# Gated cross-attention with a routed MLP on one core: the two parts of the MLP cut at six groups and two, four slots to a drain step, scatters one to a slot and sends in pairs

## The chip, the core and the metric

The kernel runs on one core of a Trainium2 chip. The core has five engines, each with its own in-order queue: TensorE (PE; its weight loads are listed as PEld), VectorE (DVE), ScalarE (ACT), GpSimd (POOL) and SyncE (SP, which here only issues DMAs). They wait for each other through semaphores. The metric is the device time of one execution in microseconds (us): 433.74 us for the kernel before, the median of 3 runs (433.06 to 433.84).

## The reference

32 sequences of 128 tokens and 128 features pass a gated cross-attention block and then a mixture of eight experts, of which each token takes two.

```python
x = x + tanh(g_xattn) * xattn(ctx, layernorm(x), mask, mask, ...)   # 8 heads of 16
# then, on the new x:
xf    = layernorm(x)
probs = softmax(xf @ router_w.T)                  # 8 experts
topv, topi = top_k(probs, 2); topv /= topv.sum() + 1e-9
h = gelu(einsum('td,edh->teh', xf, w1))           # hidden size 512
y = einsum('teh,ehd->ted', h, w2)
out = x + tanh(g_ffn) * einsum('te,ted->td', one_hot(topi) * topv, y)
```

The reference computes all experts for all tokens. The kernel computes only the two chosen ones, so it has to sort 8192 picks by expert.

## The kernel before, in words

**Attention steps.** The 32 sequences form eight groups of four. Time is cut into steps (g, k): in step (g, k) every engine does its share of whatever is due. A group G passes attention in g = G to G + 2; its output projection comes at g = G + 3 (`LAG_OUT`), its routing at g = G + 4 (`LAG_ROUTE`), its places among the picks at g = G + 5 (`LAG_SEND`). So there are 13 x 4 = 52 steps (`DRAINED` = 13), of which the last carry ever less attention.

**Scatter.** Once the position of each pick is known (`posi`, L893), POOL writes the normalised rows of the group into an HBM tensor `rows`, sorted by expert: eight indirect DMAs a group (L569), three at k = 1, three at k = 2, two at k = 3. Ahead of each batch stands a tiny POOL operation, `settled()` (L592), which carries the waits.

**Plan.** The picks of an expert fill whole slots of 128 rows. When all groups of a part are placed, PE sums the picks (L1225, L1229), and DVE computes in 16 dependent steps (`plan`, L895 to 948) which expert and which rows each slot has. After the third of these, SP writes eight rows of padding (`pad`, L464), after the last, and once the padding and the scatters of the part's last two groups have landed, SP loads slots (`load`, L477).

**Slots.** A slot n is a pipeline: PE transposes slot n (L1257), multiplies slot n - 2 by w1 (L1266) and slot n - 4 by w2 (L1277); DVE copies the weights of the slot's expert (`w1c`, L1054) and scales the result (`yo`, L1062); ACT copies the transposed rows (L708) and does the Gelu (L714); POOL sends slot n - 4 by one indirect DMA (L602) into the HBM tensor `picked`, again with a `settled()` ahead of each. Twelve buffers (`RING`) hold the rows and results of slots. There are 78 slots in two parts: with `GROUPS_A` = 5 the first part has 47 slots (five groups), the second 31 (three groups).

**Mixing.** The first 40 steps (up to (9, 3)) run alone. Each of the last 12 steps, from (10, 0), is followed by `PER` = 3 slots; the other slots follow without steps. The first plan stands at step (9, 1) on DVE, the second in four pieces from slot 33. While slots of the first part run, groups 5, 6 and 7 are still routed and scattered.

**End.** SP reads `picked` back group by group (`gather`, L484), DVE adds the two picks of each token to x (`add`, L1068) and ACT's queue stores the result (`store`, L698). For the groups of the first part this lies beside the last slots, for those of the second part it comes after the last send.

Everything above is written out in program order; no scheduler moves it. Loops are unrolled except the middle of SP's loads.

Of the kernel before, what the change touches and what calls it, by code (L numbers as in the profile page):

```python
# [8 lines left out]
I32 = mybir.dt.int32  # L9
# [5 lines left out]
BATCH = 32  # L15
T = 128
D = 128
# [27 lines left out]

GROUPS_A = 5
PARTS = (range(0, GROUPS_A), range(GROUPS_A, GROUPS))
# [26 lines left out]
KQ = 4  # L74
PER = 3
PLAN_AT = PER * (GROUP * (DRAINED - TAIL) - 1)
ADD_FROM = SLOTS_A + 11


def each_step(body):  # L80

    for g in range(TAIL):
        for k in range(GROUP):
            body(g, k)


def each_slot(step, slot):

    j = 0
    for g in range(TAIL, DRAINED):  # L90
        for k in range(GROUP):
            step(g, k)
            for j in range(j, j + PER):
                slot(j)
            j += 1
    for j in range(j, SLOTS + LAG_DOWN):
        slot(j)


# [15 lines left out]
def outbox(G):  # L115


    return G % 2, G // 2
# [14 lines left out]
def gated_cross_attention_moe(nc, x, ctxT, mask, weights, vectors, w1, w2, ident_c, tables_c,  # L133
                              integers_c, rows, picked, out):
    with ExitStack() as stack:
# [377 lines left out]
        def _(pool):  # L513
# [5 lines left out]
            def step(g, k):  # L519
# [39 lines left out]
                G = group(g, LAG_SEND)  # L559
                if SENDS[k] and G is not None:  # L560

                    i = outbox(G)[0]
                    pool.wait_ge(s_pos, POS * G + POS)
                    pool.wait_ge(s_rt, ROUTE * G + ROUTE)
                    pool.wait_ge(s_xr, 2 * G + 2)
                    settled()
                    for t in SENDS[k]:
                        pick, b = divmod(t, GROUP)
                        nc.gpsimd.indirect_dma_start(  # L569
                            out=rows, out_offset=bass.IndirectOffsetOnAxis(  # L570
                                ap=posi[:, i, pick, b:b + 1], axis=0),
                            in_=xr[:, i, pick, b, :], in_offset=None).then_inc(s_send[i], 16)
                G = group(g, 0)
                if k == 3 and G is not None:
                    if isinstance(g, int) and g == 0:
                        pool.wait_ge(s_setup, 3)
                        pool.wait_ge(s_tables, 32)
                    pool.wait_ge(s_xn, GROUP * G + GROUP)
                    nc.gpsimd.tensor_tensor(  # L579
                        xs[:, bass.ds(GROUP * G, GROUP), :], xs[:, bass.ds(GROUP * G, GROUP), :],  # L580
                        bout_g[:, :].unsqueeze(1).broadcast_to([128, GROUP, D]),
                        ALU.add).then_inc(s_xb, 1)

            bound = pool.to_reg(PICKS - 1)
# [9 lines left out]

            def slot(j):
                j = slot_of(j, LAG_DOWN)
                if j is not None:
                    r = j % RING
# [3 lines left out]
                    nc.gpsimd.indirect_dma_start(  # L602
                        out=picked, out_offset=bass.IndirectOffsetOnAxis(
                            ap=xg[:, r, D + 1:D + 2].bitcast(I32), axis=0),
                        in_=yo[:, r, :], in_offset=None, bounds_check=bound,
                        oob_is_err=False).then_inc(f_send[r], 16)

# [117 lines left out]
        def _(dve):  # L725
# [227 lines left out]
            def step(g, k):  # L953
# [12 lines left out]
                if n is not None:  # L966
# [9 lines left out]
                        o3[:, :, 0:HD], rsum[:, r, :].unsqueeze(2).broadcast_to([128, HEADS, HD]),  # L976
                        ALU.mult).then_inc(s_on, 1)
                if k == 3 and group(g, LAG_ROUTE) is not None:
                    parts[1]()
# [45 lines left out]
                if k == 2 and G is not None:  # L1025
                    parts[:] = routing(G)
                    parts[0]()
                if (g, k) == (TAIL - 1, 1):
                    counted, spread, passed, placed_slots = plan(0)
                    counted()  # L1030
                    spread()
                    passed()
                    placed_slots()
                    nc.vector.memset(before[:, :], 0.0).then_inc(s_reset, 1)
                if (g, k) == (DRAINED - 1, 3):
                    second_plan[:] = plan(1)
# [9 lines left out]
            def slot(n):  # L1046
                if 0 <= n - PLAN_AT < 4:
                    second_plan[n - PLAN_AT]()
                j = slot_of(n, 0)
# [33 lines left out]
        def _(pe):  # L1083
# [8 lines left out]
            def step(g, k):  # L1092
# [129 lines left out]
                if (g, k) == (TAIL - 1, 1):  # L1222
# [107 lines left out]
```

## Time and profile before

| | us |
|---|---|
| median of 3 runs | 433.74 |
| the profiled execution | 432.94 |
| its span, first to last instruction | 431.1 |
| first step of the plan on DVE | 220.42 |
| first transpose of a slot on PE | 236.47 |
| last send of POOL ends | 418.43 |

The span is what the rows of the profile cover; the profiled execution takes 1.84 us more than its span. Busy shares over the whole span (PE 84%, POOL 62%, DVE 53%, ACT 42%) are means over three stages: attention up to some 213 us, a stretch without slots up to 236.47 us, and the slots. A number in brackets at the end of a row is the time the engine sat idle before it, with what ended that wait.

### The profile page before, as it was taken

The page shows a single profiled execution, that of the slowest core. Times are in us where ns is not written, and L with a number is a line of the kernel's source. Part 1 is how long each engine was busy: PE and PEld are TensorE (multiplying, and loading weights), DVE is VectorE, ACT ScalarE, POOL GpSimd, SP SyncE. Part 2 cuts the span into 40 slices and gives each one's busy share as a digit, 9 for nine tenths or more (in the row PEclk, how much of TensorE's full clock was granted, in tenths as well). Part 3 has the DMA queues.
Part 4 walks back from the last instruction along what each step waited for, and adds up shares of the span by engine and source line. Part 5 has one row for each costly group of instructions (what it writes and reads, how often), then busy time and mean ns, then how long its engine had stood idle before and what let it go on. Part 6 is the DMA issues. An engine that isn't in the chain of part 4 may idle for free.

```text
span 431.1 us, 9993 instructions
## 1 busy us (share of the span) xinstructions
PE 364.2 (84%) x3067; PEld 301.1 (70%) x3067; DVE 227.2 (53%) x884; ACT 182.3 (42%) x428; POOL 268.5 (62%) x355
## 2 busy tenths in 40 slices
PE   0699999999998999999844969949985999999950
PEld 0566666776675766666532969939985999999950
DVE  1434345667868787776775444243235433465313
ACT  2144554545455455455322624433322444444410
POOL 2436355454488787868753385776776766787660
PEclk9889999999999999999885899988988999999995
DMA  7203440202014111291112221222222323855107
GB/s 223 63 26 122 124 123 25 63 26 70 28 41 99 43 39 34 69 280 29 37 52 79 65 72 54 69 57 58 66 61 76 102 72 100 247 143 136 36 13 220
DMA packets 44323, 36.04 MB, mean 84 GB/s; under 512 B 5426, under 2 KB 40151, under 8 KB 44272
## 3 DMA queue, kind: packets, MB, share of 16 engines
q1 hardware_dynamic: 35504, 24.83, 21.6%
q0 software_dynamic: 4544, 8.47, 5.8%
q10 hardware_dynamic: 4224, 2.10, 1.7%
q8 instruction: 27, 0.44, 0.4%
q14 instruction: 24, 0.20, 0.1%
HBM read 22.82 MB, written 13.47 MB: 84 GB/s over the span
## 4 chain that ended last, share of the span: by engine, by line
PE 52%; POOL 17%; issue 17%; DVE 6%; DMA 3%; another core or an unknown queue 2%; SPq 1%; ACT 0%; POOLq 0%; DVEq 0%
PE ps_ts L1266 11%; PE ps_o L1277 8%; PE ps_proj L1277 8%; PE ps_st L1266 5%; POOL rows L569 5%; POOL qblk L548 4%; POOL kblk L543 3%; PE ps_st L1106 3%; PE ps_st L1109 3%; POOL xs L579 2%; PE ps_proj L1153 1%; PE ps_ts L1123 1%; DMA maskn<-mask 1%; PE ps_o L1197 1%
## 5 line engine op out<-in xcount | busy, mean ns | idle before, releaser
L602 POOL DMA_INDIRECT picked<-yo,xg x78 | 78.6, 1008 | 13.0 <-POOL pscratch L592 8.7
L569 POOL DMA_INDIRECT rows<-xr,posi x64 | 64.1, 1001 | 16.1 <-issue 16.1
L543 POOL TENSOR_TENSOR kblk<-kT,headcol 128x512 fp32r<-128x512 f32 x32 | 33.3, 1042 | 52.1 <-ACT kT L649 51.9
L1266 PE MATMUL ps_ts<-xt,w1c 128*128 128x128 f32 x416 | 58.5, 286 | 0.9 <-issue 0.9
L961 DVE TENSOR_REDUCE rowmax<-ps_ts 128x8 fp32r<-128x1024 f32 x32 | 39.1, 1221 | 37.9 <-PE ps_ts L1127 37.9
L1266 PEld LDWEIGHTS ps_ts<-xt,w1c 128*128 128x128 f32 x416 | 53.9, 203 | 1.1 <-issue 1.1
L592 POOL TENSOR_TENSOR pscratch<-minus_half 1x1 f32<-1x1 f32 x102 | 26.4, 259 | 44.7 <-DVE yo L1062 33.5
L1109 PEld LDWEIGHTS ps_st<-negident,rowmax 128*128 128x128 f32 x256 | 31.0, 190 | 25.7 <-issue 25.7
L1277 PE MATMUL ps_o<-w2s,probT 128*128 x312 | 43.7, 284 | 6.0 <-issue 4.3
L636 ACT ACTIVATE probT<-ps_st,pencol 128x1024 f32<-128x1024 f32 x32 | 35.6, 1114 | 29.5 <-PE ps_st L1109 26.9
L714 ACT ACTIVATE probT<-ps_ts 128x512 f32<-128x512 f32 x52 | 31.1, 597 | 35.3 <-PE ps_ts L1266 23.4
L1277 PEld LDWEIGHTS ps_o<-w2s,probT 128*128 128x128 f32 x312 | 39.9, 200 | 5.9 <-issue 5.9
L1062 DVE TENSOR_SCALAR yo<-ps_o,xg 128x128 f32<-128x128 f32 x39 | 13.7, 350 | 53.8 <-PE ps_o L1277 21.3
L1277 PE MATMUL ps_proj<-w2s,probT 128*128 x312 | 41.9, 278 | 0.0
L1277 PEld LDWEIGHTS ps_proj<-w2s,probT 128*128 128x128 f32 x312 | 39.0, 196 | 0.0
L1106 PE MATMUL ps_st<-qblk,kT 64*128 64x512 f32 x128 | 38.0, 671 | 0.0
L1054 DVE COPY w1c<-w1s 128x512 f32 x78 | 33.4, 431 | 5.9 <-issue 4.3
L1109 PE MATMUL ps_st<-negident,rowmax 128*128 128x128 f32 x256 | 35.5, 281 | 0.0
L548 POOL TENSOR_TENSOR qblk<-qT,headcol 128x512 f32<-128x512 f32 x32 | 33.3, 1040 | 2.5 <-DVE qT L991 2.5
L1062 DVE TENSOR_SCALAR yo<-ps_proj,xg 128x128 f32<-128x128 f32 x39 | 13.7, 350 | 40.1 <-PE ps_proj L1277 21.4
L649 ACT ACTIVATE kT<-ps_proj,wts 128x128 f32<-128x128 f32 x32 | 11.8, 368 | 48.9 <-PE ps_proj L1159 47.6
L1266 PE MATMUL ps_st<-xt,w1c 128*128 128x128 f32 x208 | 28.9, 282 | 0.9 <-issue 0.8
(144 smaller groups left out, 675.9 us busy)
## 6 DMA issues: line engine op xcount, KB each, us to landing
xg<-rows SPq DMA_DIRECT2D x78, 65.0 KB
ctxs<-ctxT SPq DMA_DIRECT2D x32, 128.0 KB, 2.1
xs<-x SPq DMA_DIRECT2D x8, 256.0 KB
w1s<-w SPq DMA_DIRECT2D x4, 512.0 KB, 4.2
w2s<-w SPq DMA_DIRECT2D x8, 256.0 KB
maskbc<-picked SPq DMA_DIRECT2D x4, 512.0 KB
out<-xs ACTq DMA_DIRECT2D x8, 256.0 KB
maskbc<-mask SPq DMA_DIRECT2D x6, 256.0 KB
```

The source lines that it names most:

```text
L543: nc.gpsimd.tensor_tensor(kblk[:, r, :, :], kT[:, r, :].unsqueeze(1).broadcast_to([128, HALF, T]), headcol[:, :].unsqueeze(2).broadcast_to ...
L548: nc.gpsimd.tensor_tensor(qblk[:, r, :, :], qT[:, r, :].unsqueeze(1).broadcast_to([128, HALF, T]), headcol[:, :].unsqueeze(2).broadcast_to ...
L569: nc.gpsimd.indirect_dma_start(out=rows, out_offset=bass.IndirectOffsetOnAxis(ap=posi[:, i, pick, b:b + 1], axis=0), in_=xr[:, i, pick, b, ...
L602: nc.gpsimd.indirect_dma_start(out=picked, out_offset=bass.IndirectOffsetOnAxis(ap=xg[:, r, D + 1:D + 2].bitcast(I32), axis=0), in_=yo[:, ...
L636: nc.scalar.activation(probT[:, r, :, :].rearrange("p (i a) t -> p i (a t)", a=2), ps_st[:, :].rearrange("p (i c) -> p i c", c=2 * T), ACT ...
L714: nc.scalar.activation(hid[:, j % DEEP, :, :], heads(ps_score[j % DEEP][:, :]), ACT.Gelu).then_inc(f_gelu, 1)
L961: nc.vector.tensor_reduce(rowmax[:, (k - LAG_SCORE) % KQ, :], ps_ts[:, :].rearrange("p (h s) -> p h s", h=HEADS), AX.X, ALU.max).then_inc( ...
L1054: nc.vector.tensor_copy(w1c[:, j % DEEP, :], w1s[:, turn["experts"][j % REGS], :].rearrange("p o h -> p (o h)")).then_inc(f_w1, 1)
L1106: nc.tensor.matmul(ps_st[:, 512 * h:512 * (h + 1)], kT[rows_of, r, :], qblk[rows_of, r, :, :], start=True, stop=False)
L1109: last = nc.tensor.matmul(ps_st[:, h * T:(h + 1) * T], rowmax[:, r, h:h + 1].broadcast_to([128, 128]), negident[:, :], start=False, stop=h ...
L1266: last = nc.tensor.matmul(ps_score[j % DEEP][:, c * 128:(c + 1) * 128], w1c[:, j % DEEP, c * 128:(c + 1) * 128], xt[:, j % XRING, :], star ...
L1277: last = nc.tensor.matmul(ps_y[j % 2][:, 0:D], hid[:, j % DEEP, c, :], w2s[:, e, c, :].rearrange("p o d -> p (o d)"), start=(c == 0), stop ...
```

## The change

- The parts are cut at six groups and two: 55 slots in the first part, 23 in the second. The sum is 78 as before.
- The steps that run alone are now 43, up to (10, 2); the remaining 9 are followed by four slots each (36 mixed slots, as before).
- The first plan moves from the end of step (9, 1) to step (10, 2) on DVE, the PE sum that it waits for from (9, 1) to (10, 1). The second plan's pieces come from slot 28 instead of 33.
- POOL scatters groups 0 to 4 in the same batches of three, three and two, with one `settled()` a group instead of three. Group 5 is scattered in one batch of eight at (10, 1). Groups 6 and 7 are scattered between slots, one DMA a slot, from slots 5 and 21.
- POOL sends two slots at a time, after the second of them, with one `settled()`.
- On PE one wait for the end of attention (`s_on`) moves from ahead of the slots to the second slot's w2 product.

```diff
-GROUPS_A = 5
+GROUPS_A = 6
...
-PER = 3
-PLAN_AT = PER * (GROUP * (DRAINED - TAIL) - 1)
+PER = 4
...
+STEPS = [(g, k) for g in range(DRAINED) for k in range(GROUP)]
+MIXED = STEPS.index((TAIL - 1, 3))
...
+def slot_at(g, k):
+
+    return PER * (STEPS.index((g, k)) - MIXED)
...
-                if SENDS[k] and G is not None:
...
+                if G is not None and G < GROUPS_A:
+                    sends = SENDS[k] if G < GROUPS_A - 1 else range(8) if k == 1 else range(0)
+                    if sends:
+                        scatter(G, sends)
...
+            def scatter(G, sends):
+
+                i = outbox(G)[0]
+                if sends[0] == 0:
+                    pool.wait_ge(s_pos, POS * G + POS)
+                    pool.wait_ge(s_rt, ROUTE * G + ROUTE)
+                    pool.wait_ge(s_xr, 2 * G + 2)
+                    settled()
+                for t in sends:
...
+            def slot(n):
+                j = slot_of(n, LAG_DOWN)
+                if j is not None and j % 2:
                     pool.wait_ge(f_y, j + 1)
-                    wait(pool, f_settled, j)
+                    wait(pool, f_settled, j // 2)
                     settled().then_inc(f_settled, 1)
...
+                    send(j - 1)
+                    send(j)
+                G, t = divmod(n - slot_at(TAIL, 0) - 1, PER * GROUP)
+                if 0 <= G < GROUPS - GROUPS_A and t < 2 * GROUP:
+                    scatter(GROUPS_A + G, (t,))
...
+                if (g, k) == (TAIL - 1, 2):
+                    counted, spread, passed, placed_slots = plan(0)
...
-                if (g, k) == (TAIL - 1, 1):
-                    counted, spread, passed, placed_slots = plan(0)
...
-                if (g, k) == (DRAINED - 1, 2):
+                if (g, k) == (DRAINED - 1, 1):
                     pe.wait_ge(s_pos, POS * GROUPS)
...
-            pe.wait_ge(s_on, BATCH)
...
+                    if j == 1:
+                        pe.wait_ge(s_on, BATCH)
```

On POOL, from the scatters of group 4 to the first sends, this stands in the kernel before (`rows` is a scatter, `picked` a send, `pscratch` is `settled()`, `rs` belongs to the routing of a later group):

```order
L592 TENSOR_TENSOR pscratch<-minus_half 1x1
L569 DMA rows<-xr,posi 39168x130 x3
L533 TENSOR_TENSOR rs<-ve,minus_half 128x4
L592 TENSOR_TENSOR pscratch<-minus_half 1x1
L569 DMA rows<-xr,posi 39168x130 x3
L592 TENSOR_TENSOR pscratch<-minus_half 1x1
L569 DMA rows<-xr,posi 39168x130 x2
L592 TENSOR_TENSOR pscratch<-minus_half 1x1
L569 DMA rows<-xr,posi 39168x130 x3
L592 TENSOR_TENSOR pscratch<-minus_half 1x1
L602 DMA picked<-yo,xg 8192x128
```

And this in the changed kernel, the same place and on to the first pairs (lines have moved: L591 is the scatter, L604 `settled()`, L609 the send):

```order
L591 DMA rows<-xr,posi 39168x130 x3
L539 TENSOR_TENSOR rs<-ve,minus_half 128x4
L591 DMA rows<-xr,posi 39168x130 x5
L604 TENSOR_TENSOR pscratch<-minus_half 1x1
L591 DMA rows<-xr,posi 39168x130 x8
L539 TENSOR_TENSOR rs<-ve,minus_half 128x4
L604 TENSOR_TENSOR pscratch<-minus_half 1x1
L609 DMA picked<-yo,xg 8192x128 x2
L604 TENSOR_TENSOR pscratch<-minus_half 1x1
L591 DMA rows<-xr,posi 39168x130 x2
L604 TENSOR_TENSOR pscratch<-minus_half 1x1
L609 DMA picked<-yo,xg 8192x128 x2
```

The eight scatters of group 5 now stand together and ahead of the slots; behind them sends and scatters alternate by twos.

On DVE the first plan is followed in the kernel before by attention's last normalisations (`on`) and the routing of group 5 (`lmax`):

```order
L942 SCALAR_TENSOR_TENSOR slot_row<-sexp,sgone 128x47
L944 TENSOR_SCALAR slot_exp<-sexp 128x47
L1034 MEMSET before 128x4
L971 RECIPROCAL rsum<-ps_o 128x8
L974 TENSOR_TENSOR on<-ps_o,rsum 128x128
L806 TENSOR_REDUCE lmax<-ps_tail 128x4
L808 TENSOR_TENSOR lcen<-ps_tail,lmax 128x32
```

In the changed kernel it stands behind the positions of group 5 (`posi`) and behind the residual and the statistics of group 7 (`xs` to `ve`):

```order
L908 TENSOR_REDUCE pos<-placed 128x8
L912 CAST posi<-pos 128x8
L1047 TENSOR_TENSOR xs<-ps_tail,xs 128x512
L752 MEMSET scratch 128x1
L759 BN_STATS st<-xs 128x6 x4
L752 MEMSET scratch 128x1
L764 BN_AGGR mv<-st 128x2 x4
L766 TENSOR_SCALAR nm<-mv 128x4
L767 TENSOR_SCALAR ve<-mv 128x4
L929 COPY total<-ps_xT 128x8
L930 TENSOR_TENSOR prow<-total,regions 128x8
```

So attention's end and one more group's routing now run ahead of the plan, and no slot can be loaded until it is done.

## Rows read from the trace of the kernel before

**Rows 1.** The page: the span of the profiled execution.
```profile
span 431.1 us, 9993 instructions
```
**Rows 2.** Engines by stretch: us, busy and count of PE, PEld, DVE, ACT, POOL; clock, DMA.
```profile
236.40:336.20 99.80, 82.02 (x656) 80.43 (x655) 39.02 (x172) 38.78 (x87) 67.33 (x100) 0.90 0.24 66
336.20:414.00 77.80, 77.80 (x700) 77.80 (x699) 34.33 (x91) 35.76 (x81) 55.00 (x83) 1.00 0.41 115
```
**Rows 3.** The same stretches, w1 products (L1266) alone: PE, PEld; eight to a slot.
```profile
236.40:336.20 99.80, 43.97 (x296) 40.72 (x296) 0.90 0.24 66
336.20:414.00 77.80, 43.32 (x328) 39.86 (x328) 1.00 0.41 115
```
**Rows 4.** The first stretch, scatters (L569) alone, on POOL.
```profile
236.40:336.20 99.80, 22.83 (x23) 0.90 0.24 66
```
**Rows 5.** The first stretch, PE's work on attention's tail (tile ps_tail) alone.
```profile
236.40:336.20 99.80, 4.91 (x41) 0.90 0.24 66
```
**Rows 6.** The chain that ended last: start us, us, what.
```profile
283.53 5.54 another core or an unknown queue
```
**Rows 7.** POOL in order of time: one unbroken run, its first and last rows.
```profile
248.73 1.04 POOL L569 DMA_INDIRECT rows<-xr,posi  x1 [0.17 <-issue]
...
256.77 1.25 POOL L569 DMA_INDIRECT rows<-xr,posi  x1 [0.15 <-issue]
258.33 0.96 POOL L569 DMA_INDIRECT rows<-xr,posi  x1 [0.31 <-issue]
```
**Rows 8.** PE and DVE in order of time, beside that run.
```profile
256.55 1.70 PE L1277 MATMUL ps_o<-w2s,probT 128*128 x8
...
256.75 0.42 DVE L1054 COPY w1c<-w1s 128x512 f32 x1
260.52 0.35 DVE L1062 TENSOR_SCALAR yo<-ps_o,xg 128x128 f32<-128x128 f32 x1 [3.36 <-remote]
```
**Rows 9.** DVE in order of time, around the first plan.
```profile
220.42 0.16 DVE L910 COPY total<-ps_xT 128x8 f32<-128x8 f32 x1
...
226.02 0.21 DVE L971 RECIPROCAL rsum<-ps_o 128x8 f32<-128x8 f32 x1
...
233.39 0.18 DVE L874 TENSOR_TENSOR place<-ps_tail,regions 128x32 f32<-128x32 f32 x1
...
240.75 0.69 DVE L1021 TENSOR_TENSOR xs<-ps_tail,xs 128x512 f32<-128x512 f32 x1 [4.26 <-PE ps_tail L1175]
...
242.88 0.16 DVE L748 TENSOR_SCALAR ve<-mv 128x4 f32<-128x4 f32 x1
```
**Rows 10.** PE in order of time, around the first slots.
```profile
236.47 0.42 PE L1257 MATMUL ps_xT<-ident,xg 128*128 128x128 f32 x1
...
237.86 1.93 PE L1266 MATMUL ps_ts<-xt,w1c 128*128 128x128 f32 x8
```
**Rows 11.** SP in order of time: padding and loads, merged.
```profile
221.71 6.67 SPq L467 DMA_DIRECT2D rows<-padrow  x8
232.38 67.85 SPq L482 DMA_DIRECT2D xg<-rows  x31
```
**Rows 12.** The page's DMA issues: KB each, median us from issue to landing.
```profile
ctxs<-ctxT SPq DMA_DIRECT2D x32, 128.0 KB, 2.1
```
**Rows 13.** POOL in order of time: an attention step with scatters.
```profile
157.71 1.04 POOL L548 TENSOR_TENSOR qblk<-qT,headcol 128x512 f32<-128x512 f32 x1 [0.50 <-DVE qT L991]
158.71 0.18 POOL L592 TENSOR_TENSOR pscratch<-minus_half 1x1 f32<-1x1 f32 x1
159.05 1.01 POOL L569 DMA_INDIRECT rows<-xr,posi  x1 [0.16 <-issue]
```
**Rows 14.** POOL, SP and DVE in order of time: the end.
```profile
417.43 1.00 POOL L602 DMA_INDIRECT picked<-yo,xg  x1 [0.16 <-issue]
420.22 0.38 SPq L485 DMA_DIRECT2D kblk<-picked  x1
...
425.48 2.90 DVE L1074 TENSOR_TENSOR xs<-xs,qblk 128x512 f32<-128x512 f32 x4 [0.20 <-DMA qblk<-picked]
```

More of the change, by code:

```diff
@@ L74 @@
 KQ = 4
-PER = 3
-PLAN_AT = PER * (GROUP * (DRAINED - TAIL) - 1)
+PER = 4
 ADD_FROM = SLOTS_A + 11
+STEPS = [(g, k) for g in range(DRAINED) for k in range(GROUP)]
+MIXED = STEPS.index((TAIL - 1, 3))
 def each_step(body):
-    for g in range(TAIL):
-        for k in range(GROUP):
-            body(g, k)
+    for g, k in STEPS[:MIXED]:
+        body(g, k)
 def each_slot(step, slot):
     j = 0
[L90 to L95, printed above, removed]
+    for g, k in STEPS[MIXED:]:
+        step(g, k)
+        for j in range(j, j + PER):
+            slot(j)
+        j += 1
     for j in range(j, SLOTS + LAG_DOWN):
         slot(j)
+def slot_at(g, k):
+    return PER * (STEPS.index((g, k)) - MIXED)
 def sequence(g, k, lag):
@@ L559, in step @@
                 G = group(g, LAG_SEND)
-                if SENDS[k] and G is not None:
[L562 to L572, printed above, removed]
+                if G is not None and G < GROUPS_A:
+                    sends = SENDS[k] if G < GROUPS_A - 1 else range(8) if k == 1 else range(0)
+                    if sends:
+                        scatter(G, sends)
                 G = group(g, 0)
@@ L582, in step @@
                         ALU.add).then_inc(s_xb, 1)
+            def scatter(G, sends):
[6 more added lines that the diff above has]
+                for t in sends:
+                    pick, b = divmod(t, GROUP)
+                    nc.gpsimd.indirect_dma_start(
+                        out=rows, out_offset=bass.IndirectOffsetOnAxis(
+                            ap=posi[:, i, pick, b:b + 1], axis=0),
+                        in_=xr[:, i, pick, b, :], in_offset=None).then_inc(s_send[i], 16)
             bound = pool.to_reg(PICKS - 1)
@@ L593, in settled, with send @@
                                                minus_half[0:1, 0:1], ALU.add)
[L595 to L598, printed above, removed]
+            def send(j):
+                r = j % RING
+                nc.gpsimd.indirect_dma_start(
+                    out=picked, out_offset=bass.IndirectOffsetOnAxis(
+                        ap=xg[:, r, D + 1:D + 2].bitcast(I32), axis=0),
+                    in_=yo[:, r, :], in_offset=None, bounds_check=bound,
+                    oob_is_err=False).then_inc(f_send[r], 16)
+            def slot(n):
+                j = slot_of(n, LAG_DOWN)
+                if j is not None and j % 2:
                     pool.wait_ge(f_y, j + 1)
-                    wait(pool, f_settled, j)
+                    wait(pool, f_settled, j // 2)
                     settled().then_inc(f_settled, 1)
[L602 to L606, printed above, removed]
+                    send(j - 1)
[3 more added lines that the diff above has]
+                    scatter(GROUPS_A + G, (t,))
             each_step(step)
@@ L977, in step @@
                         ALU.mult).then_inc(s_on, 1)
+                if (g, k) == (TAIL - 1, 2):
+                    counted, spread, passed, placed_slots = plan(0)
+                    counted()
+                    spread()
+                    passed()
+                    placed_slots()
+                    nc.vector.memset(before[:, :], 0.0).then_inc(s_reset, 1)
                 if k == 3 and group(g, LAG_ROUTE) is not None:
@@ L1027, in step @@
                     parts[0]()
-                if (g, k) == (TAIL - 1, 1):
-                    counted, spread, passed, placed_slots = plan(0)
[L1030 to L1035, printed above, removed]
+                if (g, k) == (DRAINED - 1, 2):
                     second_plan[:] = plan(1)
@@ L1046, in slot @@
             def slot(n):
-                if 0 <= n - PLAN_AT < 4:
-                    second_plan[n - PLAN_AT]()
+                piece = n - slot_at(DRAINED - 1, 2)
+                if 0 <= piece < 4:
+                    second_plan[piece]()
                 j = slot_of(n, 0)
```

## The prediction, written before the changed kernel ran

> **What bounds the kernel now.** I read the busy times by stretch first, then the chain of waits, then the engines in order of time where the chain leaves PE.
>
> The slots run in two stretches [rows 2]. From 336.2 to 414 us PE is busy for 77.8 of 77.8 us at a granted clock of 1.00, and w1 products stand there for 328 / 8 = 41 slots [rows 3]: 1.90 us a slot, and PE sets it. From 236.4 to 336.2 us, where steps and slots are mixed, 99.8 us hold only 296 / 8 = 37 slots at a clock of 0.90. At 1.90 us these would take 70.2 us. Of the other 29.6 us, 4.9 are PE's work for attention's tail [rows 5]; 24.7 us are lost to waits and the lower clock after them.
>
> What are these waits? The chain names one of 5.54 us that it can put down to no engine [rows 6]. Another lies beside an unbroken run of eight indirect DMAs on POOL, from 248.73 to 259.29 us [rows 7]. In it PE's w2 product stands at 256.55 for 1.70 us, so it is over at 258.25, but the DVE operation that needs it starts at 260.52, after 3.36 us of idling with no known releaser, and about a microsecond after POOL's run has ended [rows 8]. I read this as PE's signals being held back while POOL issues indirect DMAs back to back. The stretch has 23 scatters [rows 4], each beside the sends; 24.7 / 23 = 1.07 us lost for a scatter. In the second stretch, with sends alone and gaps between them, nothing is lost.
>
> The third bound is the stretch without slots: the plan starts at 220.42 [rows 9], the first transpose at 236.47 [rows 10]. All that moves this start moves the end, as PE has 1.90 us of work for every slot behind it.
>
> **The change part by part.** Times are those of the profiled execution: its span is 431.1 us [rows 1] and its time 432.94 us, 0.8 us under the median of 433.74; I add the sum to the median.
>
> *The start of the slots.* In the kernel before, the plan holds DVE from 220.42 to 226.02, 5.60 us, ahead of attention's last normalisations [rows 9]. Without it there, the place of group 5 (`place`, 233.39) comes 5.6 us earlier, at 227.8. But now the plan needs it. Behind `place` come the transposes, the output product of group 7, its residual and its statistics; only then does DVE reach the plan. From `place` to the residual there are now 240.75 - 233.39 = 7.36 us; of these a w1 product of 1.93 us [rows 10] goes, as no slots run yet, and the output product runs at the lower clock, for which I add half of that again: 6.4 us. Residual and statistics take 243.04 - 240.75 = 2.3 us. Unhindered, the plan would start at 227.8 + 6.4 + 2.3 = 236.5.
>
> It is hindered: the eight scatters of group 5 start a microsecond after `place`, and they are such a run, as long as that of rows 7 (10.5 us). The signals of the output product and of the sum fall into its middle. The hold lies between nothing and 6.3 us (to a microsecond after the run); I take the 3.4 us of the nearest row [rows 8]. The plan starts at 239.9.
>
> From the plan's start to the first transpose: the eight padding rows were issued from 221.71 over 6.67 us [rows 11], so the last at 228.38, 7.96 us after the plan's start. The padding lands after some 2.1 us (the only small load with a time to landing, [rows 12]), SP then takes 0.8 us for the first load (a padding row's pitch, 6.67 / 8), which lands after 2.1 us again: 13.0 us. The first transpose comes at 252.9 instead of 236.47: **+16.4 us**, between +13.0 and +19.3. The longer plan (55 slots) lies beside the padding and costs nothing; if SP were faster than that, the bound would be the eight scatters, which end at some 239.5 and have landed by then.
>
> *Carriers in attention.* Two `settled()` fewer for each of groups 0 to 3 while attention still runs; each is 0.18 us and 0.16 us of gap [rows 13]. Eight times 0.34 us is 2.7 us. POOL is nearly without gaps there, but in each round it waits 0.50 us for DVE once [rows 13], which swallows the part ahead of it. I take half: **-1.4 us** (0 to -2.7).
>
> *PE's tail of attention.* Of four batches of group 6 and 7 that stood between slots, two now come before them: half of 4.9 us [rows 5], **-2.5 us**.
>
> *Waits in the mixed slots.* 16 scatters remain instead of 23 (group 5 has left). At 1.07 us each that is 17.2 us instead of 24.7: **-7.5 us**. Does one scatter a slot, with sends in pairs, lower the price of one? POOL's demand in such a stretch: two sends and two scatters in two slots, each 0.96 to 1.04 us with 0.16 to 0.31 us of gap [rows 7], with one carrier of 0.34 us: about 5.2 us against PE's 3.8. So POOL cannot keep up in slots 5 to 12 and 21 to 28, and its runs there are longer than the eight of rows 7. By POOL's surplus alone, 1.4 us in each of eight pairs of slots, 11 us would be left. The bounds are 5.5 us (one wait as in rows 6 stays) and 24.7 (nothing is gained); 17.2 lies between.
>
> *Pairs in the other slots.* Two sends and a carrier are 2.6 us in 3.8 us: POOL has a gap of 1.2 us in every pair. A signal of PE that is held to the end of the second send is needed two slots later, so PE does not see it; the bound below is nothing. Without that cover each of some 20 pairs would cost up to a microsecond.
>
> *The end.* Two groups remain to be gathered after the last send instead of three: two of the six additions go, 2.90 / 4 = 0.73 us each [rows 14], -1.5 us. The last pair is sent after its second slot: the last send, which ends at 418.43 now, is queued behind its partner and a whole pair, for which I take +1.1 us, up to one slot (1.9). Together **-0.4 us**. Six groups, not five, are gathered beside the last 23 slots; DVE, which is busy for 34 of 77.8 us there [rows 2], has room for two more additions (1.5 us if not).
>
> *Nothing* for the wait on `s_on` (attention's end lies 20 us ahead of the slots) and for the second plan, which lies five slots earlier in a part that is eight slots longer; its loads have more time than before.
>
> Sum: 16.4 - 1.4 - 2.5 - 7.5 - 0.4 = **+4.6 us**: the span goes to 435.7, the median to 433.74 + 4.6 = 438.3 us.
>
> A row and a rule: the scatter at 256.77 takes 1.25 us [rows 7], 0.29 more than the next, and a weight copy of DVE stands beside its start [rows 8]. The mean of the 23 is 22.83 / 23 = 0.99 us, so this is an exception. The Trainium skill (SBUF — State Buffer, "SBUF: two separate sides") says that GpSimd and a VectorE operation in a two-port mode, which an fp32 copy within SBUF can be, lock each other out of a shared port pair, so that descriptors cannot be written until the copy ends. By that rule POOL's denser DMAs would meet a copy in every slot; this is the fourth rival, which follows.
>
> **The rivals.**
>
> 1. *The spread dissolves the waits* (faster). If a scatter a slot leaves PE's signals room, only 5.5 us of waits are left: 16.4 - 1.4 - 2.5 - 19.2 - 0.4 = -7.1, 426.6 us. For it: single sends with gaps cost nothing in the second stretch. Against it: 5.2 us of DMAs in 3.8 us of slots leave no gaps. It decides where the mixed slots run under some 2.1 us each.
> 2. *The start is not held* (about level). Without a hold the plan starts at 236.5: +13.0 instead of +16.4, a sum of +1.2, 434.9 us; a little less waiting makes it no change. Against it: rows 7 and 8.
> 3. *The waits stay* (slower still). Longer runs of POOL take back what the missing group gives: 24.7 us stay, a sum of +12.1, 445.8 us. For it: POOL's demand in the scatter slots is 1.4 times PE's.
> 4. *DVE's copies stretch POOL's DMAs.* 16 scatters by 0.29 us, 4.6 us more: +9.2, 442.9 us. Against it: the mean of 0.99 us.
> 5. *Pairs hurt the pure slots.* Twenty pairs by a microsecond: +24.6, 458 us; I see nothing for it but the longer hold.
>
> **How the numbers follow.** Forecast (435 to 443 us) 0.46; rival 1 0.20; rival 2 0.13; rival 3 0.14; rival 4 0.05; rival 5 0.02. The extremes of the bounds give 433.74 + 13.0 - 2.7 - 2.5 - 19.2 - 1.5 = 421 and 433.74 + 19.3 - 2.5 + 1.9 + 1.5 = 454 us. Leaving a tenth on either side, the range is 426 to 448 us; the forecast's own is 435 to 443. What a measurement can tell from no change is 0.2%, 0.9 us. Faster by more: rival 1 and a quarter of rival 2, 0.23. Within it: half of rival 2, 0.07. Slower: 0.70.
>
> **What would show it.** The first transpose at 250 to 256 us shows the start right; under 247 it is wrong. The plan on DVE should start some 12 us after `place` of group 5, with an idle of DVE ahead of the residual of group 7 that no releaser explains. The mixed slots should take about 2.4 us each, with waits of PE in slots 5 to 12 and 21 to 28 and none between; if they take 2.1 or less, rival 1 holds; 2.6 or more, rival 3. The slots behind them should stay at 1.90 us with PE busy throughout; if not, rival 5. Scatters of more than 1.2 us by the dozen would show rival 4. From the last w2 product to the end the time should be that of before within 2 us.

## The result, and the profile after

The changed kernel takes 438.26 us (median of 10 runs, 436.82 to 438.67), the kernel before 433.43 us in the same runs: a ratio of 1.0106, with a 95% interval of 1.0083 to 1.0129, so 4.8 us more. The forecast was +4.6 us. The sum came out, but two of its terms did not, and the experiments below show that the time is lost elsewhere than the prediction says.

The execution profiled took 439.83 us, 1.6 us more than the median, and that of before lies 0.5 us below its own (433.43); so the spans in the table differ by 6.9 us and the medians by 4.8. Its stretches, in the order of [rows 2]: the engines' busy times and counts, TensorE's clock, the DMA share and GB/s. The first holds slots mixed with steps (37 slots, as in the row of before), the second slots alone, the third runs from the last slot's w1 products to the end.

```profile
248.10:343.70 95.60, 83.15 (x635) 79.76 (x636) 33.77 (x127) 34.94 (x82) 53.81 (x68) 0.89 0.24 62
343.70:419.30 75.60, 75.60 (x681) 75.60 (x680) 35.38 (x91) 33.06 (x79) 47.27 (x61) 1.00 0.45 126
419.30:438.00 18.70, 3.73 (x34) 3.54 (x32) 4.17 (x8) 0.60 (x1) 5.84 (x8) 0.69 0.36 108
```

| from the trace, us | before | after | difference | forecast |
|---|---|---|---|---|
| to the first transpose of a slot | 236.4 | 248.1 | +11.7 | +16.4 - 1.4 = +15.0 |
| the 37 mixed slots | 99.8 | 95.6 | -4.2 | -2.5 - 7.5 = -10.0 |
| from there to the end | 94.9 | 94.3 | -0.6 | -0.4 |
| sum (spans 431.1 and 438.0) | | | +6.9 | +4.6 |

*The start.* DVE (first fence), PE, POOL and SP in order of time; start, duration, line and operation, and in brackets the idle time ahead with its releaser. They answer to [rows 9 to 11].

```profile
225.32 0.18 DVE L893 TENSOR_TENSOR place<-ps_tail,regions 128x32 f32<-128x32 f32 x1
...
232.79 0.69 DVE L1047 TENSOR_TENSOR xs<-ps_tail,xs 128x512 f32<-128x512 f32 x1 [6.34 <-PE ps_tail L1195]
...
234.99 0.16 DVE L929 COPY total<-ps_xT 128x8 f32<-128x8 f32 x1
```

```profile
229.35 2.05 PE L1195 MATMUL ps_tail<-wout_g,onT 128*128 128x128 f32 x8 [0.78 <-ACT x2nT L679]
...
248.17 0.47 PE L1276 MATMUL ps_xT<-ident,xg 128*128 128x128 f32 x1 [3.52 <-DMA xg<-rows]
```

```profile
227.11 0.98 POOL L591 DMA_INDIRECT rows<-xr,posi  x1 [0.16 <-issue]
...
235.97 1.18 POOL L591 DMA_INDIRECT rows<-xr,posi  x1 [0.31 <-issue]
```

```profile
236.34 7.31 SPq L473 DMA_DIRECT2D rows<-padrow  x8
```

The output product of group 7 is over at 229.35 + 2.05 = 231.40, in the middle of POOL's run of eight scatters, and the residual that needs it starts at 232.79. So its signal is 1.4 us late, and it does not wait for the run's end. From the plan's start to the first transpose it is 248.17 - 234.99 = 13.18 us.

*The mixed slots.* Of the 95.6 us, 37 x 1.898 = 70.2 are slots and 2.25 PE's work on attention's tail (first fence, tile ps_tail); 23.1 us are lost, over 16 scatters (second fence, L591). It was 24.7 us over 23 [rows 4, 5].

```profile
248.10:343.70 95.60, 2.25 (x18) 1.97 (x18) 0.90 (x5) 0.59 (x1) 0.89 0.24 62
```

```profile
248.10:343.70 95.60, 15.41 (x16) 0.89 0.24 62
```

Among the slots the longest wait shows the mechanism at its clearest. PE, DVE, ACT and POOL in order of time, as in [rows 7, 8]:

```profile
315.88 1.06 PE L1298 MATMUL ps_proj<-w2s,probT 128*128 x8
```

```profile
323.86 0.35 DVE L1082 TENSOR_SCALAR yo<-ps_proj,xg 128x128 f32<-128x128 f32 x1 [7.07 <-remote]
```

```profile
323.89 0.28 ACT L727 ACTIVATE xt<-ps_st 128x128 f32<-128x128 f32 x1 [3.71 <-remote]
```

```profile
312.45 1.02 POOL L609 DMA_INDIRECT picked<-yo,xg  x1 [0.16 <-POOL pscratch L604]
...
321.52 0.96 POOL L591 DMA_INDIRECT rows<-xr,posi  x1 [0.30 <-issue]
```

The w2 product is over at 316.94; the DVE operation that takes its result starts at 323.86, 6.9 us later, after 7.07 us of idling that the trace puts down to no engine of the core. The product ends in the middle of a run of eight indirect DMAs on POOL, from 312.45 to 322.48, one every 1.3 us, and DVE starts 1.4 us behind that run. DVE's operation also waits for the landing of an earlier send; but ACT, whose copy here waits for PE alone by the program, starts in the same moment, and the trace has the raising of the semaphore that only the w2 products raise at 323.84. So it is PE's signal that is late.

*The end*, POOL, SP and DVE in order of time, as in [rows 14]: the last send of the last pair, the gathers of two groups, the four additions.

```profile
425.98 0.98 POOL L609 DMA_INDIRECT picked<-yo,xg  x1 [0.31 <-issue]
428.70 1.06 SPq L491 DMA_DIRECT2D qblk<-picked  x2
432.38 2.87 DVE L1094 TENSOR_TENSOR xs<-xs,qblk 128x512 f32<-128x512 f32 x4 [8.96 <-DMA qblk<-picked]
```

### The profile page after: what moved, and what is told of

Same layout as the page of the kernel before. It is cut to its first block, busy times and chain, and to the rows that moved or that the text cites. A ratio compares the mean times of both kernels' runs of the same rounds, so it can differ in the third digit from the quotient of the medians.

```text
span 438.0 us, 9880 instructions
## 1 busy us (share of the span) xinstructions
PE 368.3 (84%) x3067; PEld 304.5 (70%) x3067; DVE 226.3 (52%) x884; ACT 178.2 (41%) x426; POOL 255.4 (58%) x300
## 4 chain that ended last, share of the span: by engine, by line
PE 60%; issue 20%; SPq 4%; DVE 4%; POOL 4%; DMA 4%; another core or an unknown queue 2%; ACT 0%; POOLq 0%; DVEq 0%
PE ps_ts L1285 11%; PE ps_proj L1298 8%; PE ps_o L1298 8%; PE ps_st L1285 5%; PE ps_st L1126 4%; PE ps_st L1129 4%; PE ps_proj L1173 2%; PE ps_ts L1143 2%; PE ps_proj L1177 2%; PE ps_o L1217 2%; PE ps_ts L1147 2%; DMA maskn<-mask 1%; DVE x2n L1034 1%; POOL qblk L554 1%
## 5 line engine op out<-in xcount | busy, mean ns | idle before, releaser
L609 POOL DMA_INDIRECT picked<-yo,xg x78 | 79.5, 1019 | 18.0 <-issue 14.1
L591 POOL DMA_INDIRECT rows<-xr,posi x64 | 63.2, 988 | 17.2 <-issue 17.0
L1285 PE MATMUL ps_ts<-xt,w1c 128*128 128x128 f32 x416 | 59.4, 285 | 3.1 <-issue 2.9
L1298 PE MATMUL ps_proj<-w2s,probT 128*128 x312 | 43.7, 284 | 6.6 <-issue 3.5
L604 POOL TENSOR_TENSOR pscratch<-minus_half 1x1 f32<-1x1 f32 x47 | 13.1, 280 | 60.3 <-DVE yo L1082 58.5
L1126 PE MATMUL ps_st<-qblk,kT 64*128 64x512 f32 x128 | 36.3, 644 | 0.0
```

Source lines behind the costliest of these rows:

```text
L591: nc.gpsimd.indirect_dma_start(out=rows, out_offset=bass.IndirectOffsetOnAxis(ap=posi[:, i, pick, b:b + 1], axis=0), in_=xr[:, i, pick, b, ...
L609: nc.gpsimd.indirect_dma_start(out=picked, out_offset=bass.IndirectOffsetOnAxis(ap=xg[:, r, D + 1:D + 2].bitcast(I32), axis=0), in_=yo[:, ...
L1126: nc.tensor.matmul(ps_st[:, 512 * h:512 * (h + 1)], kT[rows_of, r, :], qblk[rows_of, r, :, :], start=True, stop=False)
L1285: last = nc.tensor.matmul(ps_score[j % DEEP][:, c * 128:(c + 1) * 128], w1c[:, j % DEEP, c * 128:(c + 1) * 128], xt[:, j % XRING, :], star ...
```

## The experiments

Ratios are to the kernel before, run beside each. Two theories were put up. Theory 1: PE's signals are held back while POOL issues indirect DMAs close together. Theory 2: POOL is merely the slower engine in the slots with scatters, and PE waits for it.

### Is it the cut, or POOL's order?

The changed kernel with the cut at five groups (and three slots a step), and everything else as changed:

```
-GROUPS_A = 6
+GROUPS_A = 5
-PER = 4
+PER = 3
```

> The changed kernel with the parts cut at five and three groups again, three slots to a drain step; pairs, scatters one to a slot and the plan behind its group's place stay. Theory 1 (the cut costs the start; PE's signals are held while POOL issues indirect DMAs back to back): the first transpose comes at some 236 us instead of 248.2 (-12), PE's tail work between slots goes up by 2.4, eight more scatters among the slots cost 8 x 1.2 = 9.6 us (19.2 us lost over 16 scatters in the changed kernel), the end +1.5: 438.3 - 12 + 2.4 + 9.6 + 1.5 = 440 us. Theory 2 (the loss in the mixed slots does not follow the number of scatters): -12 + 2.4 + 1.5, about 430 us.

Measured: 442.92 us, ratio 1.0213 (1.0149 to 1.0276); theory 1's 440 us, not 430. The first transpose stands at 236.3, as in the kernel before. So this kernel and the one before have the cut, the slots a step, the start and the number of scatters in common, and differ in POOL's order above all. Here are their first 39 slots, from slot 0's w1 products on, first this kernel, then the one before:

```profile
238.30:350.70 112.40, 92.92 (x696) 88.19 (x696) 40.15 (x175) 39.95 (x91) 62.74 (x80) 0.89 0.24 61
```

```profile
237.90:340.10 102.20, 84.94 (x687) 83.72 (x687) 40.43 (x175) 40.14 (x89) 68.80 (x103) 0.91 0.25 66
```

POOL is busy for 6 us less and the slots take 10 us more. That was the first sign that the order, one scatter a slot and pairs, is what costs.

Next, the sends single again, the cut at six:

```
-if j is not None and j % 2:
+if j is not None:
     ...
-    settled().then_inc(f_settled, 1)
-    send(j - 1)
-    send(j)
+    settled().then_inc(f_settled, 1)
+    send(j)
```

> The changed kernel with every send alone and a carrier for each again. Theory 1 (the length of POOL's unbroken runs decides, not the pairing): the runs in the scatter slots are as long as before, with 0.34 us more of POOL for every pair of slots; the mixed stretch within 3 us of the changed kernel's, the slots behind it at 1.90 us, the last send 1.1 us earlier: 436 to 441 us. Rival (pairs make the runs): each scatter slot gets a gap, the waits of 19 us fall by half, 429 us.

Measured: 436.09 us, 1.0052 (1.0010 to 1.0093). Theory 1's range, yet about 0.5% under the changed kernel. Then POOL's order of before among the slots, under the new cut:

```
-G, t = divmod(n - slot_at(TAIL, 0) - 1, PER * GROUP)
-...
-    scatter(GROUPS_A + G, (t,))
+elif G is not None and SENDS[k]:        # in the steps
+    scatter(G, SENDS[k])
     ...                                 # and single sends as above
```

> The changed kernel with POOL's order of before: scatters in runs of three, three and two at the steps, every send alone with a carrier. Of the change the cut at six groups, four slots a step and the moved plan stay. Theory 1 (each scatter among the slots costs about a microsecond, in whatever order): as the changed kernel or a little less, 434 to 438 us. Theory 3 (the cut is a gain, and one scatter a slot with pairs spoils it, as the run with five groups at 442.9 us suggests): 429 us or less. If it lies above 440 us, the bursts of three hold PE more than single scatters.

Measured: 432.53 us, 1.0002 (0.9971 to 1.0033): level with before, below the 434 to 438 us of theory 1's first price, but not the 429 of theory 3, by which the cut is a gain. The 36 slots from slot 0's w1 products to those of slot 36 take 84.8 us here and 92.1 in the changed kernel (the execution profiled here took 430.46 us, 2.1 us under its median):

```profile
248.50:333.30 84.80, 75.41 (x615) 73.07 (x615) 33.04 (x125) 33.32 (x79) 56.71 (x83) 0.95 0.24 67
```

```profile
249.70:341.80 92.10, 80.03 (x616) 77.22 (x616) 33.09 (x125) 33.15 (x78) 52.58 (x66) 0.89 0.23 61
```

The fourth combination, scatters in runs with sends in pairs (the first half of the last edit alone), and the changed kernel once more beside it:

> The changed kernel with scatters in runs of three, three and two at the steps, and sends still in pairs: the fourth combination beside the changed kernel (one a slot, pairs: 1.0106 of before), single sends (one a slot: 1.0052) and runs with single sends (1.0002). If both edits on POOL's order cost about 0.5% each, independently: 1.005, 435 us. If only the two together cost: 1.000, 432.5 us. If pairs behind a run of three make the longest runs of all (eight and more DMAs): 1.010 or more, 437 us.

> The changed kernel once more, unaltered, beside the kernels of this call: 436 to 439 us, as measured; its trace shows how much the waits of the mixed slots differ from one execution to the next (92.1 us from the first w1 product to that of slot 36 in the first trace; 88 to 93 expected).

Measured: 433.78 us, 1.0078 (1.0050 to 1.0107), more than the 1.005 of two independent edits and less than 1.010; and for the changed kernel 435.66 us, 1.0137 (1.0098 to 1.0176), just under the 436 to 439 us expected, as the kernel before was faster beside it too (430.17). All four:

| | one scatter a slot | runs of 3, 3, 2 |
|---|---|---|
| sends in pairs | 1.0106, again 1.0137 | 1.0078 |
| single sends | 1.0052 | 1.0002 |

Pairs cost 0.5 to 0.8%, one scatter a slot 0.3 to 0.6%. Each of these differences is hardly larger than its own interval (0.4 to 0.6%); it is the two rows and the two columns together that show both costs, and whether they are independent stays open. The cut at six groups with the moved plan is worth nothing either way, within 0.3%: what it loses at the start the fewer scatters give back. In the second trace of the changed kernel the same 36 slots took 88.3 us instead of 92.1, and the 37 mixed slots 91.6 instead of 95.6, so the waits differ by 4 us from one execution to the next:

```profile
246.70:335.00 88.30, 76.65 (x615) 74.06 (x615) 33.03 (x125) 33.46 (x78) 53.29 (x66) 0.94 0.24 64
245.40:337.00 91.60, 79.57 (x635) 76.66 (x636) 33.71 (x127) 34.79 (x82) 54.55 (x68) 0.93 0.25 64
```

### Is it DMAs, or POOL's time?

Each scatter among the slots gave way to a POOL operation as long that uses no DMA. This kernel leaves out the routing of groups 6 and 7, and the slots of the second part hold padding; the slots compared here are all of the first part.

```
-scatter(GROUPS_A + G, (t,))
+nc.gpsimd.tensor_tensor(qblk[:, t % KQ, :, :], qT[:, 0, :]..., headcol[:, :]..., ALU.mult)
```

> The changed kernel with each of the 16 scatters among the slots replaced by a POOL operation of the same length (128 x 512 fp32, 1.04 us) that moves nothing through DMA; groups 6 and 7 are thus not routed (their rows are filled with padding at the start, and at the end two other groups are gathered in their place). POOL's time per slot stays the same. Theory 1 (PE's signals are held by indirect DMAs issued back to back): the runs of DMAs are broken by compute, the delays of PE's signals fall to under 1.1 us and the waits of the mixed slots from 19 us to under 5: some 424 us. Theory 2 (POOL is merely the slower engine there): the waits stay at 11 to 19 us, 430 to 438 us.

Measured: 423.55 us, 0.9811 (0.9756 to 0.9866): theory 1's 424, and theory 2 falls. The same 36 slots, then DVE's costliest groups there (count, busy time, mean ns, idle time ahead by releaser), of this kernel and of the changed one:

```profile
248.80:324.90 76.10, 71.56 (x616) 70.48 (x616) 45.79 (x125) 34.46 (x79) 53.29 (x66) 0.97 0.22 60
```

```profile
L1092 DVE COPY w1c<-w1s 128x512 f32 x35 | 25.7, 734 | 7.0 <-PE ps_ts L1303 4.4 <-issue 1.2 <-DVE tw L889 0.8
L1100 DVE TENSOR_SCALAR yo<-ps_proj,xg 128x128 f32<-128x128 f32 x17 | 5.9, 344 | 12.4 <-PE ps_proj L1316 6.3 <-PE ps_o L1316 3.1 <-issue 3.0
L1100 DVE TENSOR_SCALAR yo<-ps_o,xg 128x128 f32<-128x128 f32 x16 | 5.6, 348 | 10.3 <-PE ps_o L1316 10.3
```

```profile
L1074 DVE COPY w1c<-w1s 128x512 f32 x35 | 15.4, 441 | 7.8 <-PE ps_ts L1285 4.9 <-issue 1.4 <-DVE tw L871 0.8
L1082 DVE TENSOR_SCALAR yo<-ps_o,xg 128x128 f32<-128x128 f32 x17 | 6.0, 351 | 25.8 <-PE ps_o L1298 13.8 <-PE ps_proj L1298 6.9 <-remote 5.1
L1082 DVE TENSOR_SCALAR yo<-ps_proj,xg 128x128 f32<-128x128 f32 x17 | 5.9, 350 | 26.7 <-remote 13.3 <-PE ps_proj L1298 9.2 <-issue 2.2
```

POOL is as busy as in the changed kernel (53.29 us to 52.58), the slots take 16.0 us less, and the 5.1 + 13.3 = 18.4 us that DVE idled without a known releaser are gone. Against the second trace of the changed kernel it is 12.2 us less, and by the medians 13 to 14. Of the 16.0 us, PE's idle time gives 7.5, and 8.5 come from its busy time: the same 616 matmuls take 71.56 us instead of 80.03, at a granted clock of 0.97 instead of 0.89. So about half of the price is not the waits, but the lower clock that goes with them. Nor is it the amount of traffic: the pure slots move 126 GB/s and the mixed ones 62 (the first rows of the section on the result), and the pure slots lose nothing.

Then pauses instead: three carriers behind every scatter among the slots.

```
 scatter(GROUPS_A + G, (t,))
+for _ in range(3):
+    settled()
```

> The changed kernel with three more carriers (1x1 operations, 0.34 us each with their gaps) behind every scatter among the slots: POOL pauses some 1.0 us in its run of DMAs, and works 16 us longer in all. Theory 1: a microsecond without a DMA lets PE's signals through; the longest delay falls from 5.3 to under 2 us, but POOL's demand of 7.3 us for two slots of 3.8 makes it late: waits of 15 to 25 us, 434 to 443 us. Theory 2 (POOL's length alone): POOL's surplus grows by 16 us and so do the waits: 450 to 454 us.

Measured: 437.78 us, 1.0115 (1.0082 to 1.0147), no slower than without the carriers: theory 2's 450 us is out once more. But theory 1 failed in a detail that matters, the pause of a microsecond that should let signals through. PE, DVE and POOL:

```profile
269.07 1.06 PE L1300 MATMUL ps_proj<-w2s,probT 128*128 x8
```

```profile
276.03 0.35 DVE L1084 TENSOR_SCALAR yo<-ps_proj,xg 128x128 f32<-128x128 f32 x1 [2.62 <-remote]
```

```profile
272.22 0.97 POOL L591 DMA_INDIRECT rows<-xr,posi  x1 [0.30 <-issue]
273.19 0.54 POOL L604 TENSOR_TENSOR pscratch<-minus_half 1x1 f32<-1x1 f32 x3
273.89 0.98 POOL L591 DMA_INDIRECT rows<-xr,posi  x1 [0.16 <-issue]
274.90 0.62 POOL L604 TENSOR_TENSOR pscratch<-minus_half 1x1 f32<-1x1 f32 x4
275.68 1.01 POOL L609 DMA_INDIRECT picked<-yo,xg  x1 [0.16 <-POOL pscratch L604]
```

The carriers open a gap of only 0.70 and 0.81 us between DMAs, and the DVE operation still starts 5.9 us after its product's end at 270.13 (for the last 2.62 us of that DVE idles with no releaser; before, it was busy with routing); ACT's next copy, which waits for PE alone, starts at 276.06. So an unbroken run is not the condition. The theory was changed to: it counts how densely DMAs are issued. The test of that adds DMAs where nothing was ever lost, in the pure slots, without making POOL the slower engine:

```
+AGAIN = range(45, SLOTS, 3)
     send(j)
+    if j in AGAIN:
+        send(j, f_again[j])             # to a buffer that nobody reads
     ...                                 # SP and DVE wait for it too
```

> The changed kernel with single sends (436.1 us), and in the 33 slots behind the mixed ones every third send issued a second time, to a buffer that nobody reads: 11 indirect DMAs more, four in three slots of 5.69 us. POOL needs 3 x 1.35 + 1.3 = 5.35 us for them, so it is still the faster engine. Theory 1 in its revised form (what counts is how densely DMAs are issued, not unbroken runs: the run with pauses kept signals for 4.5 us at one DMA per 1.55 us, compute in place of scatters at one per 1.9 us did not): at one per 1.42 us PE's signals arrive 2 us and more late and the slots from 45 on, 1.90 us without exception so far, show waits: 5 to 12 us more, 441 to 448 us. Theory 2 (PE only waits where POOL is the slower engine): 1.90 us a slot throughout, 436 to 437 us.

Measured: 443.80 us, 1.0317 (1.0254 to 1.0380), against 1.0052 with single sends alone; inside the 441 to 448 us of the revised theory 1. Slots 45 to 77, this kernel, then the one with single sends:

```profile
352.90:417.20 64.30, 62.29 (x544) 61.05 (x544) 28.54 (x73) 24.96 (x61) 48.00 (x69) 1.00 0.45 127
```

```profile
356.60:417.00 60.40, 60.40 (x544) 60.40 (x543) 29.42 (x75) 27.46 (x63) 43.31 (x65) 1.00 0.48 136
```

and a w2 product of the last slots on PE with the DVE operation that takes it:

```profile
416.22 1.06 PE L1307 MATMUL ps_proj<-w2s,probT 128*128 x8
423.09 0.35 DVE L1091 TENSOR_SCALAR yo<-ps_proj,xg 128x128 f32<-128x128 f32 x1 [3.42 <-remote]
```

For the first time pure slots lose time: 3.9 us here, and 6.0 us more behind them (23.9 us from the last w1 products to the end, 17.9 with single sends). The signal of the product shown is 5.8 us late. POOL itself stood idle for DVE now and then (1.39 us at 390.6, 1.10 at 397.1). Nor is the end POOL catching up: PE's last w2 product ends 10.2 us after the start of its last w1 products, against 3.7 with single sends, and POOL's last send ends 3.0 us after that product, against 2.7. So eleven DMAs more cost (3.9 + 6.0) / 11 = 0.9 us each, nearly as much as a scatter; where the signals are late they come at about one in 1.5 us. (The kernel with compute had 32 sends in its 76.1 us, one in 2.4 us, not the 1.9 of the expectation; one in 1.9 us is the pure slots.)

### Can the waits and the start be mended?

Scatters in every second slot:

```
-if 0 <= G < GROUPS - GROUPS_A and t < 2 * GROUP:
-    scatter(GROUPS_A + G, (t,))
+if 0 <= G < GROUPS - GROUPS_A and t % 2 == 0:
+    scatter(GROUPS_A + G, (t // 2,))
```

> The changed kernel with the scatters of groups 6 and 7 in every second slot instead of every slot (16 scatters over 32 slots instead of 16 over two times eight). Theory 1 (a run of six or more indirect DMAs without a gap holds PE's signals): POOL's demand falls from 5.2 to 4.2 us for two slots of 3.8 us, still no gap, so the runs go on and PE's signals are held in more places; but POOL's surplus is 0.4 x 16 = 6 us instead of 11: waits of 10 to 20 us, 430 to 440 us. Theory 2 (POOL's surplus alone makes the waits): 19 us fall to some 8 us, 427 us. If the waits go altogether (420 us), a hold needs more POOL work in a row than three DMAs in two slots.

Measured: 434.19 us, 1.0045 (1.0017 to 1.0073): theory 1's range, some 0.6% under the changed kernel; the waits are shorter, and the last stands at slot 42 instead of 29.

The plan a step earlier:

```
-if (g, k) == (TAIL - 1, 2):             # DVE: counted ... placed_slots
+if (g, k) == (TAIL - 1, 0):             # behind position(G)
-if (g, k) == (TAIL - 1, 1):             # PE: the count's product
+if (g, k) == (TAIL - 1, 0):             # behind the transposes of attention's output
```

> The changed kernel with the first plan and the count that it needs moved one step up: the count's product directly behind the transposes of attention's last output, the plan directly behind the positions of group 5, ahead of attention's last residual, beside which DVE was idle for 6.34 us. Theory: the plan starts at some 227.5 us instead of 235.0; the first load must then wait for the eight scatters of group 5, which end at 237.2 and land some 2 us later, so the first transpose comes at 241 to 242.5 instead of 248.2; the rest stays: 438.3 - 6.5 = 432 us (429 to 434). Rival: the count's signal is held behind the scatters of group 5 as the later ones were (by 2 to 4 us), and the residual is late by as much: nothing gained, 436 to 438 us.

Measured: 435.67 us, 1.0051 (1.0016 to 1.0086), between the theory's 432 and its rival. The plan starts at 225.6, even earlier than forecast, but then the padding and the residual run beside POOL's scatters of group 5 (225.78 to 235.68). SP, then PE and DVE:

```profile
226.92 13.41 SPq L473 DMA_DIRECT2D rows<-padrow  x8
```

```profile
228.12 2.05 PE L1200 MATMUL ps_tail<-wout_g,onT 128*128 128x128 f32 x8 [0.78 <-issue]
237.91 0.69 DVE L1047 TENSOR_TENSOR xs<-ps_tail,xs 128x512 f32<-128x512 f32 x1 [4.87 <-remote]
```

Eight padding rows take SP 13.41 us instead of 7.31, so the first transpose comes at 244.3 instead of 241 to 242.5; and the output product, over at 230.17, reaches DVE 7.7 us late. Last, the mended parts together, with scatters in every second slot and in runs:

> The changed kernel with the three edits together that each took about 0.5% off: the plan a step earlier, a scatter in every second slot, sends alone. If the three are independent (the first moves the start, the other two POOL's order): 438.3 - 2.4 - 2.6 - 2.3, about 430.5 us, 0.5% under the kernel before. If the second and third are the same gain, 433 us, level with before. If single sends with a carrier each close the gaps that the spread leaves (POOL 4.5 us for two slots instead of 4.2): 435 us.

> The plan a step earlier, scatters in runs of three, three and two, single sends. If the early plan takes off its 2.4 us here too: 432.5 - 2.4 = 430 us. If what made the combination with a scatter in every second slot as fast as 427.3 us is the early plan with single sends, 427 us here too; if it was the spread, 430 us or more.

Measured: 427.34 us, 0.9875 (0.9816 to 0.9933), below all three values expected, and 428.02 us, 0.9971 (0.9945 to 0.9998), between the two. Both are faster than the changed kernel and than the one before, the second only just. The kernel before took 432.41 us beside the first and 430.17 beside the second; the ratios speak for the spread, the times do not, so whether it is worth anything beside the early plan and single sends stays open.

## Why the prediction came out, step by step

**The bound and the mechanism** were read rightly from [rows 6 to 8]: what is lost among the slots is lost to late signals of PE beside POOL's DMAs, and to the lower clock after them. The traces show the late signals, and the run with compute in place of scatters shows that the DMAs are the cause and not POOL's time. The condition was read too narrowly: it need not be DMAs back to back, as gaps of 0.7 to 0.8 us between them did not let the signals through.

**The start** was forecast at +15.0 with the carriers and came out at +11.7. Without the carriers' 1.3 that is +13.0, the very bound that was set for a start without any hold, and the first transpose at 248.2 lies between the 247 and the 250 us that were to tell wrong from right. In the second trace it stands at 245.5, and from 245.9 to 248.6 in the seven other kernels with the same start: the term was 3 to 6 us too large. In the first trace two pieces were mis-sized. The hold on the output product's signal, taken as the 3.4 us of [rows 8], was 1.4. And `place` came 8.1 us earlier, not 5.6 + 1.4 = 7.0. From the normalisation behind the statistics to `place` there were 233.39 - 226.02 = 7.37 us [rows 9]; now, without the plan between these two, 225.32 - 219.17 = 6.15. In the kernel before PE stood still beside the plan, came back at a granted clock of 0.50, and its product's signal was late beside five scatters of POOL that end at 228.54. These rows of before say it, PE and then ACT:

```profile
226.70 1.08 PE L1197 MATMUL ps_o<-probT,vals 128*32 128x128 f32 x16 [6.11 <-issue]
```

```profile
229.20 0.39 ACT L666 ACTIVATE oT<-ps_o 128x256 f32<-128x256 f32 x1 [8.95 <-PE ps_o L1197]
```

The product ends at 227.78 and ACT takes it up 1.4 us later; in the changed kernel the same product takes 0.64 us and ACT starts 0.5 us behind it. So beside the plan there had been a hold and a slower product, 0.9 + 0.4 us, which the prediction overlooked; that they went with the plan is read from the rows, and no run isolates it. The rest held: residual to plan 2.2 us (2.3 forecast), plan to first transpose 13.2 (13.0), carriers 1.3 (1.4), read at the residual of group 6, which moved from 218.22 to 216.96. The sign named for the hold did not show: the plan starts 9.7 us after `place`, not 12, and DVE's idle time ahead of the residual has a releaser, PE.

**The mixed waits** are the step that failed. 17.2 us were to be left at the old price of 1.07 us a scatter; 23.1 were left in the profiled execution and 91.6 - 70.2 - 2.8 = 18.6 in the second, so 1.2 to 1.4 us a scatter. The question asked there, whether one scatter a slot with pairs lowers the price, had the answer that it raises it. With POOL's old order the 36 slots take 84.8 us, 3.5 to 7.3 us less than in the two traces of the changed kernel. Where the waits stand was nearly right: by the starts of the w1 products, the slots longer than 2.3 us are 9, 12, 13, 23 to 25, 28 and 29, where 5 to 12 and 21 to 28 were named.

**Pairs** were costed at +1.1 us at the end and nothing else. The end is nearly right: 18.7 us from the last w1 products with pairs, 17.8 to 17.9 without. But pairs cost 0.5 to 0.8%, 2.2 to 3.3 us, so more than a microsecond falls into the mixed slots, a term that the prediction put at nothing. By which single wait, the traces do not settle.

**PE's tail** gave 2.7 us (2.5 forecast), 2.1 in the second trace; **the end**, from the last w1 products, came out at -0.4 us, as forecast: pairs give back most of what the missing group saves.

So the +4.6 us were reached by another way, and that they fit is luck: in the profiled execution the start came out 3.3 us under its forecast and the mixed slots 5.8 us over. The prediction puts the loss on the cut (start against scatters) and next to nothing on POOL's order. The runs put nothing on the cut and about +1.1% on the order.

**The rivals.** That the spread dissolves the waits is out: 95.6 / 37 = 2.58 us a mixed slot, not 2.1. That the start is not held is nearly what happened there, without its result. That the waits stay (24.7 us) is closest to the profiled execution, but not to the second. Copies that stretch scatters did not show: 15.41 / 16 = 0.96 us each. Pure slots under pairs stayed at 1.90 us.

## What to carry to other kernels

Where one engine issues many software DMAs, count them per microsecond beside another engine's handshakes, not only the busy time of the engine that issues them: here 16 scatters cost 12 to 16 us on a kernel's critical path, against compute of the same length in their place. Spreading such work is not kinder by itself and has to be tried: one scatter in every slot was the worst of the three orders here; runs of three, three and two, and one in every second slot, were both better. And a sum that meets the measurement is no proof of its terms: only undoing the parts one by one showed that the cut was worth nothing.

## What the runs showed of the hardware

- PE's signals arrived 6.9 and 7.7 us late with POOL issuing an indirect DMA every 1.3 us, still 5.9 us late at about one in 1.5 us with gaps of 0.7 to 0.8 us between them, and in time for PE at one in 1.9 us (the pure slots). What they share with POOL's DMAs no run here shows.
- SP's issues of eight padding rows took 13.41 us beside group 5's run of eight scatters (13.38 and 12.93 in the two kernels with the mended parts together) and 7.31 behind it; but in the kernel before they took 6.67 [rows 11] beside five scatters, one in 1.4 us. What slows them is not settled.
- DVE's weight copies took 441 ns in the mean beside POOL's DMAs and 734 beside POOL's compute on 128 x 512 operands. The median is 426 and 427 ns; six of 35 copies, those that met POOL's compute, took 1.22 to 2.98 us. The Trainium skill (SBUF — State Buffer, "SBUF: two separate sides") says that a GpSimd operation and a VectorE operation in a two-port mode take a shared port pair in turn, the whole instruction long. The trace agrees with that for compute; the rival that was drawn from it for DMAs did not show.
